# Masked attention stage: bf16 row maxima written straight into the turned matrix, a new order on VectorE and TensorE, and 2 KB transfer runs

### What is the reference?

```python
qs = _split_heads(query @ Wq + bq)          # 16 heads of 8
ks = _split_heads(key @ Wk + bk)
vs = _split_heads(value @ Wv + bv)
scores = jnp.einsum('bhqd,bhkd->bhqk', qs, ks) / jnp.sqrt(jnp.float32(D_K))
scores = jnp.where(mask[:, None, :, :] == 0, -jnp.inf, scores)
attn = jax.nn.softmax(scores, axis=-1)
x = jnp.einsum('bhqk,bhkd->bhqd', attn, vs)
x = x.transpose(0, 2, 1, 3).reshape(query.shape[0], -1, H * D_K)
return x @ Wo + bo
# caller: x = x + tanh(g_xattn[1]) * (the above, with query = layernorm(x))
```

### Which lines change?

The fills of the padded layouts move ahead of GpSimd's first rests. The maxima are written as bf16 straight into `peak_rows` by the reduction; the split into two bf16 parts (`split_peaks`) goes, with it the second half of `sel`, and the lower bound -BIG/16 is applied by VectorE when it takes the turned maxima out of PSUM (`clip_peaks`), which was a ScalarE copy (`peaks`). VectorE does `lo_o` and `residual` of sequence b-1 ahead of the third and the fourth maxima of b+1. On TensorE `turn_peaks` comes after the projections of the next sets, and `scores` waits for the turned maxima after its products of queries and keys. `q_slots` is laid out so that a partition's part of one transfer is one run of 2 KB (eight runs of 256 B before).

```diff
-        q_slots = sb("q_slots", [P, 2, HG, 2, HG, P], F16)
+        q_slots = sb("q_slots", [P, 2, HG, TILES, 2, P], F16)
@@ prep: sel
-                for n in range(2 * G):
+                for n in range(G):
...
-                                       base=-(32 * (n // 2) + 4 * (n % 2)), pattern=[[-1, HG], [0, P]],
+                                       base=-32 * n, pattern=[[-1, HG], [0, P]],
@@ first attention, gpsimd
+                pool.memset(q_slots[:, :, :, :, :, :], 0.0).then_inc(c_blank, 1)
+                pool.memset(k_groups[:, :, :, :, :], 0.0).then_inc(c_blank, 1)
+                pool.memset(v1[:, :, :, 0, :, D1:D1 + 1], 1.0).then_inc(c_blank, 1)
+                pool.memset(v1[:, :, :, 1, :, D1:D1 + 1], 0.0).then_inc(c_blank, 1)
+                pool.memset(peak_rows[:, :, :], 0.0).then_inc(c_blank, 1)
...
                 for n in range(G):
                     group(n, n % 2)
-                pool.memset(q_slots[:, :, :, :, :, :], 0.0).then_inc(c_blank, 1)
-                pool.memset(k_groups[:, :, :, :, :], 0.0).then_inc(c_blank, 1)
-                pool.memset(v1[:, :, :, 0, :, D1:D1 + 1], 1.0).then_inc(c_blank, 1)
-                pool.memset(v1[:, :, :, 1, :, D1:D1 + 1], 0.0).then_inc(c_blank, 1)
-                pool.memset(peak_rows[:, :, :], 0.0).then_inc(c_blank, 1)
@@ masked attention, sync
-                            sp.dma_start(q_slots[rows, par, :, :, h % HG, :], q_all[rows, :, :, :])\
+                            sp.dma_start(q_slots[rows, par, h % HG, :, :, :], q_all[rows, :, :, :])\
@@ scalar
-                    def peaks(a, t):
-                        act.wait_ge(c_pk_turn, a + 1)
-                        act.activation(peak1T[:, t % 2, :], ROUGH1[0][:, 0:P], ACT.Copy).then_inc(c_peakT, 1)
...
-                            if more >= 1 or j < 3:
-                                peaks(b + 1, (j + 1) % T)
...
-                    peaks(0, 0)
@@ vector
                     def maxima(a, i):
                         dve.wait_ge(c_rough, HG * a + i + 1)
-                        dve.tensor_reduce(peak1[:, :, i], ROUGH1[i % 2][:, :].rearrange("p (g k) -> p g k", k=P),
+                        ahead(dve, c_pk_turn, a)
+                        dve.tensor_reduce(peak_rows[:, :, i], ROUGH1[i % 2][:, :].rearrange("p (g k) -> p g k", k=P),
                                           AX.X, ALU.max).then_inc(c_max, 1)
-                    def split_peaks(a):
-                        dve.wait_ge(c_max, HG * a + HG)
-                        ahead(dve, c_pk_turn, a)
-                        dve.tensor_scalar(peak_rows[:, :, 0:HG], peak1[:, :, :], -BIG / 16, None, ALU.max).then_inc(c_pk_hi, 1)
-                        dve.wait_ge(c_pk_hi, a + 1)
-                        dve.scalar_tensor_tensor(out=peak_rows[:, :, HG:2 * HG], in0=peak1[:, :, :], scalar=-BIG / 16,
-                                                 in1=peak_rows[:, :, 0:HG], op0=ALU.max, op1=ALU.subtract).then_inc(c_pk, 1)
+                    def clip_peaks(a, t):
+                        dve.wait_ge(c_pk_turn, a + 1)
+                        dve.tensor_scalar(peak1T[:, t % 2, :], ROUGH1[0][:, 0:P], -BIG / 16, None, ALU.max).then_inc(c_peakT, 1)
...
                                 maxima(a, 1)
-                                maxima(a, 2)
                             if before:
                                 lo_o(b - 1)
                             if after:
-                                maxima(a, 3)
-                                split_peaks(a)
+                                maxima(a, 2)
                             if before:
                                 residual(b - 1)
+                            if after:
+                                maxima(a, 3)
+                                clip_peaks(a, (j + 1) % T)
...
                     lo_q(0)
+                    lo_k(0, 0)
                     hide_masked(0, 0)
-                    lo_k(0, 0)
@@ tensor
                     def turn_peaks(a):
-                        pe.wait_ge(c_pk, a + 1)
+                        pe.wait_ge(c_max, HG * a + HG)
...
                     def scores(b, t, par):
 
-                        pe.wait_ge(c_peakT, b + 1)
                         mask_scores(b, t, par, G - 1)
                         rows = [slice(32 * g, 32 * g + 32) for g in range(G)]
                         for ks, qs in ((0, 0), (0, 1), (1, 0)):
                             for g in range(G):
-                                pe.matmul(SCORE1[g][:, :], k_all[rows[g], par, ks, t * P:(t + 1) * P],
-                                          q_slots[rows[g], par, t, qs, :, :].rearrange("p i q -> p (i q)"),
+                                pe.matmul(SCORE1[g][:, :].rearrange("p (i q) -> p i q", q=P), k_all[rows[g], par, ks, t * P:(t + 1) * P],
+                                          q_slots[rows[g], par, :, t, qs, :],
                                           start=False, stop=False)
+                        pe.wait_ge(c_peakT, b + 1)
...
                                 mask_scores(a, at, ap, 2)
-                                turn_peaks(a)
                             if j == 0 and more >= 1:
                                 project_k(s + 1, b)
...
                                 project_q(s + 2, b)
+                            if after:
+                                turn_peaks(a)
                             times_v(b, j, par, 2)
...
                     turn(1)
-                    project_q(1)
...
                         mask_scores(0, 0, 0, g)
+                    project_q(1)
                     sets_in(pe, run)
```

More of the change, by code:

```diff
@@ L1270, in gated_layers @@
             hide = b_sb("hide", [P, 2, T, P], BF16)
-            peak1 = b_sb("peak1", [P, G, HG])
             peak1T = b_sb("peak1T", [P, 2, P], BF16)
@@ L1288, in gated_layers @@
             c_max = sem("c_max")
-            c_pk_hi = sem("c_pk_hi")
-            c_pk = sem("c_pk")
             c_pk_turn = sem("c_pk_turn")
@@ L1551, in _ @@
                         maxima(0, i)
-                    split_peaks(0)
+                    clip_peaks(0, 0)
                     sets_in(dve, run)
@@ L1599, in rough @@
                                   hide[:, par, t, :].unsqueeze(1).broadcast_to([P, G, P]), start=True, stop=False)
-                        pe.matmul(to[:, :], q_slots[:, par, t, 0, i, :],
+                        pe.matmul(to[:, :], q_slots[:, par, i, t, 0, :],
                                   k_groups[:, par, t, :, :].rearrange("p g k -> p (g k)"), start=False, stop=True)\
```

### Where does the old version spend its time?

One profiled execution on the slowest core, in us unless ns is written; L12 is line 12 of the kernel. 1 busy time (PEld: TensorE's weight loads), 2 busy tenths in 40 slices (PEclk: granted clock), 3 DMA queues, 4 the chain that ended last, 5 costly groups with the idle time before them and its releaser, 6 DMA issues. The chain is left out here.

```text
span 1174.3 us, 34972 instructions
## 1 busy us (share of the span) xinstructions
PE 993.8 (85%) x12162; PEld 689.7 (59%) x12207; DVE 870.0 (74%) x2065; ACT 679.4 (58%) x1356; POOL 596.1 (51%) x882
## 2 busy tenths in 40 slices
PE   4567999999999999874377787778767999999998
PEld 3546777877877787653144444444434666666665
DVE  6958898889889888655366667666645777777775
ACT  4535676677767767543155555555544656666664
POOL 5717555455555545517044566455662555545554
PEclk9778999999999999988588888888877999999999
DMA  9130000000000000000111000110000000000000
GB/s 251 41 82 11 11 11 11 9 10 13 9 9 13 9 9 8 4 1 0 15 15 15 10 8 11 13 15 9 8 2 1 11 1 11 9 9 9 9 9 10
DMA packets 44083, 20.92 MB, mean 18 GB/s; under 512 B 28982, under 2 KB 40556, under 8 KB 44012
## 3 DMA queue, kind: packets, MB, share of 16 engines
q1 hardware_dynamic: 42396, 18.72, 7.3%
q10 hardware_dynamic: 1616, 1.25, 0.4%
HBM read 12.61 MB, written 2.10 MB: 13 GB/s over the span
## 5 line engine op out<-in xcount | busy, mean ns | idle before, releaser
L655 POOL TENSOR_TENSOR prob_lo<-prob,prob_hi 128x512 f16<-128x512 f32 x128 | 148.2, 1158 | 186.7 <-ACT prob_hi L699 186.7
L1353 POOL TENSOR_TENSOR pr_lo<-pr,pr_hi 128x512 f16<-128x512 f32 x128 | 144.1, 1157 | 148.3 <-ACT pr_hi L1396 148.1
L1792 POOL TENSOR_TENSOR g_s<-g,g_s 128x512 f16<-128x512 f32 x128 | 145.6, 1158 | 141.5 <-ACT g_s L1825 141.5
L1924 DVE SCALAR_TENSOR_TENSOR g<-bank,cols,silu 128x512 f32<-128x512 f32 x128 | 94.0, 748 | 42.7 <-ACT silu L1818 22.9
L698 ACT ACTIVATE prob<-bank 128x512 f32<-128x512 f32 x128 | 76.4, 597 | 81.7 <-PE bank L934 71.2
L1818 ACT ACTIVATE silu<-bank,cols 128x512 f32<-128x512 f32 x128 | 86.8, 685 | 58.8 <-PE bank L117 58.3
L1395 ACT ACTIVATE pr<-bank 128x512 f32<-128x512 f32 x128 | 79.7, 622 | 49.7 <-PE bank L1626 49.7
L1478 DVE TENSOR_REDUCE peak<-bank 128x4 f32<-128x512 f32 x128 | 86.1, 690 | 27.5 <-PE bank L1600 23.2
L115 PE MATMUL bank<-xcT,qk 128*128 128x128 f16 x512 | 94.9, 223 | 9.1 <-DVE v_s L782 7.6
L1825 ACT ACTIVATE g_s<-g 128x512 f16<-128x512 f32 x128 | 80.0, 630 | 34.2 <-DVE g L1924 27.7
L115 PE MATMUL bank<-zT,up 128*128 128x512 f16 x256 | 97.8, 382 | 0.0
(11 more groups left out here) (303 smaller groups left out, 3521.3 us busy)
## 6 DMA issues: line engine op xcount, KB each, us to landing
ctx_in<-ctx SPq DMA_DIRECT2D x32, 64.0 KB, 1.8
ctxT<-xcT SPq DMA_DIRECT2D x32, 64.0 KB, 2.0
q_slots<-q_all SPq DMA_DIRECT2D x128, 16.0 KB
x_out<-acc SPq DMA_DIRECT2D x8, 256.0 KB, 2.3
w_s<-L_ffn_W SPq DMA_DIRECT2D x1, 1024.0 KB, 10.2
k_groups<-k_all SPq DMA_DIRECT2D x32, 32.0 KB, 1.9
wq_s<-L_xattn_w_q SPq DMA_DIRECT2D x1, 512.0 KB, 4.2
wk_s<-L_xattn_w_k SPq DMA_DIRECT2D x1, 512.0 KB, 5.4
```

Source lines behind the costliest of these rows:

```text
L655: pool.tensor_tensor(prob_lo[:, par, :], prob[:, par, :], prob_hi[:, par, :], ALU.subtract).then_inc(problo_done, 1)
L1353: pool.tensor_tensor(pr_lo[:, g, :], pr[:, g, :], pr_hi[:, g, :], ALU.subtract).then_inc(c_lo, 1)
L1792: pool.tensor_tensor(g_s[:, e % 2, c, 1, :], g32[:, c, :], g_s[:, e % 2, c, 0, :], ALU.subtract).then_inc(g_lo, 1)
L1924: dve.scalar_tensor_tensor(out=g32[:, c, :], in0=H3B[c][:, :], scalar=b3_col[:, C * e + c:C * e + c + 1], in1=silu[:, c, :], op0=ALU.add, ...
```

### How long did it take before?

| | before |
|---|---|
| median of 3 runs | 1178.9 us (1178.19 to 1181.0) |
| the profiled execution's own time | 1176.02 us |
| span of the profiled execution | 1174.3 us |
| busy: PE, DVE, ACT, POOL | 993.8, 870.0, 679.4, 596.1 us |
| busy in 600 to 700 us (masked attention): PE, DVE, ACT, POOL | 78.87, 68.60, 54.67, 54.10 us |
| transfers of the main queue | 42396 packets, 18.72 MB |

### What was expected?

In masked attention the prediction took TensorE as nearest the limit (78.87 us busy of 100), with its wait for the split maxima on the path. Gains of 27 + 8 + 1 = 36 us gave 1143 us, range 1124 to 1160.

### What happened to the run time?

New time over old: 0.946, so faster.

The changed kernel takes 1118.03 us (median; 1114.34 to 1118.15) against 1179.88 us of the kernel before: ratio 0.946, 95% interval 0.9437 to 0.9483.

| stretch | before | after | gained |
|---|---|---|---|
| up to the first normalization of masked attention | 559.08 | 554.50 | 4.6 |
| from there to the first `turn_peaks` | 27.94 | 26.77 | 1.2 |
| first to last `turn_peaks` (31 sequences) | 279.9 | 226.9 | 53.0 |
| from there to the end, experts included | 307.4 | 308.2 | -0.8 |

What follows compares the result with a forecast made beforehand.

Steps and rivals of the forecast that it cites:

- The wait on TensorE as the place where the change acts: Masked attention: TensorE's largest single wait, for the split maxima, is on the path; 40.1 us over 29 sequences, 1.4 each.
- The split costs 1.3 us, and most of it is given back by the residual: Masked attention, VectorE: removing the split saves about 1.3 us, but residual and statistics, 0.6 us, now precede the last maximum.
- TensorE's work for the next sets moves into the wait, and the products of queries and keys come ahead of the turned maxima: Masked attention, TensorE: 0.4 to 0.7 us of next-set work fits the wait; with the products, 0.6 to 1.1 us a sequence.
- the 27 us: Masked attention: likely gain from TensorE's new order over 31 sequences, within 20 to 34 us.
- The clock: named, priced at nothing: Masked attention, TensorE: less idle time may also lift the granted clock, 0.87 before; no time for it in the sum.
- The fills of the padded layouts: 8 us forecast: First attention, GpSimd: fills moved into 19 us of idle time before its first rests cost nothing; about 8 us gained.
- 2 KB runs and the shorter selection: 1 us forecast: Start of a stage: 2 KB runs and shorter selection matrix matter once, 1 or 2 us; 1 in the sum.
- the way to the other side that was feared: Masked attention: maxima slip over 1.5 us, strided query-slot reads slow twelve score products; stage loses 20 us, 1191; slower 0.03.

### Why the prediction had the direction right and the size wrong

1143 us was forecast, 1124 to 1160; 1118.0 us was measured, 62 us gained instead of 36, with 53 us of them (by the traces) in the sequences of masked attention, where 27 had been forecast. Two steps failed: the forecast took most of the split's 1.3 us as given back by the new order of VectorE, where taking the split away alone gave the whole 53 us; and it put the clock at nothing, where 12 to 25 us of the 53 were the clock's. What it counted on instead, TensorE's new order, gave nothing when it was made alone. That the direction came out right rests on a part of the change that it had nearly written off, and is in part luck.

**The main cause.** Between the last row maximum and the turn of the maxima stood a split of two small VectorE operations. The second reads two operands from SBUF and did not finish while GpSimd's last rest of the sequence (the fp16 rest of a group of probabilities) ran: it took 1.08 us instead of 0.17, and ended 0.02 to 0.04 us after GpSimd's fourth rest in 30 of 31 sequences. TensorE waited for it (1.4 us a sequence), and 20 times in 32 sequences its clock fell to 1.2 GHz for about 3.4 us. Removing the split alone from the kernel before gave 1125.4 us and a stage as fast as the full change. Leaving the split and cutting GpSimd's fourth rest to 16 of its 512 columns gave 1138.8 us with the split's second operation at 0.18 us: 1.42 us a sequence, 38 of the 46 us that the full change gained in the same 27 sequences. Of the 1.42 us, 0.9 is the hold itself (1.08 against 0.18); the other 0.5, by subtraction, came with it, as spells at half clock nearly ceased where the operation was cut. The Trainium skill ("GPSIMD Engine Reference", section "8. Key points") says that GpSimd shares its SBUF interfaces with VectorE, with contention for VectorE instructions in a two-port mode or with two SBUF inputs; the trace agrees for the second operation, and shows that here it is a hold to the end of GpSimd's instruction. The split's first operation, with one SBUF input, was held as well (0.85 us in the one sequence in which it met the fourth rest); whether it ran in such a mode no trace shows.

**The wait on TensorE as the place where the change acts: right.** It was the largest wait of the stage (40.1 us over 29 sequences) and is 3.3 us after.

**The split costs 1.3 us, and most of it is given back by the residual: wrong, the first step that failed.** The last maximum does follow the residual, and VectorE does wait for TensorE's output ahead of it (23.3 us in 27 sequences). But the kernel with the split away and the residual in its old place needs 226.4 us for the sequences, the changed one 226.9: the new orders together cost nothing. TensorE's turns run in that time in the changed kernel's timeline and leave 0.32 us of waiting; that this is the reason no run shows by itself. With the split put back into the changed kernel, where its second operation comes after GpSimd's fourth rest, the kernel took 1136.3 us in one run, 18 us more. And the forecast took 1.08 us as the operation's own cost and did not ask why 16 elements should take so long.

**TensorE's work for the next sets moves into the wait, and the products of queries and keys come ahead of the turned maxima, 0.6 to 1.1 us a sequence: the size of the 27 us, and not borne out.** With TensorE's order alone the kernel took 1179.9 us, no gain: the turns and projections wait for the residual, which stood behind the split. With VectorE's order beside it 1144.6 us, although the split was kept; how much of these 35 us TensorE's order has is open, as no run had VectorE's alone. Since that order puts the split where GpSimd's fourth rest ends (its second operation took 0.18 us), it takes away the same hold as removing the split does, and the gains do not add up.

**The clock: named, priced at nothing, the second step that failed.** The sum held 0 us for it. The same 3005 products needed 24.6 us less busy time after the change, and time at half clock fell from 68 to 7 us. Five useless products a sequence, put into the wait of the kernel before, took the time at half clock to 11 us and made the kernel 14 us faster, 12 us of it in the stage, with the hold as long as before. From these two, an estimate: the clock was worth between 12 and 25 of the 53 us, and the shorter waits 28 to 41, where 20 to 34 had been forecast. The Trainium skill ("TensorE: Matmul & The Clock Gate", section "HAM oscillation — how this bites in real kernels") describes a loop whose waits for transfers, of 3 to 5 us, bring the throttle back in every round. The trace agrees that pauses in a loop bring it back, with a granted clock of 0.58 after a stretch in which TensorE was busy for 2.48 of 4 us; but here no pause was longer than 1.49 us, and it came back in 20 of 32 sequences.

**The fills of the padded layouts: 8 us forecast, 4.6 in the two profiled executions.** No run had them alone; over all traces of the case the sequences of masked attention start 4 to 8 us earlier where the fills are early. The 8 us pause of ScalarE at the second sequence is gone. But the fills did not cost nothing in GpSimd's idle time. In the changed kernel (timeline, start of the first attention):

```profile
62.20 7.17 POOL L650 MEMSET q_slots<- 128x8192 f16 x1
...
63.75 5.69 DVE L758 TENSOR_SCALAR xn<-xs,mean,rstd 128x128 f32<-128x128 f32 x1
```

The normalization, 0.34 us before, ends at 69.44 us, with the fill (69.37), and GpSimd's first rest starts at 86.23 us instead of 81.97. It is the same pattern as in the main cause, an operation with an SBUF input that ends with GpSimd's instruction, and was overlooked for the same reason: idle time of GpSimd was taken as free without asking what VectorE does in it.

**2 KB runs and the shorter selection: 1 us forecast; the stage's start took 1.2 us less.** Packets of the main queue fell from 42396 to 35228. No run had the layout alone, so its part in this is open. In the sequences it is worth nothing that shows: the kernel before with both new orders and the changed kernel with the split put back, which differ by the layout, the fills and the engine that takes the turned maxima out, both took 213.7 us for the last 27. A price of the strided reads, the way to the other side that was feared, does not show: the twelve score products took 0.82 us before and 0.83 after, both at full clock.

### What carries over to other kernels?

A small VectorE operation that takes several times its shortest duration is being held: compare its end with the ends of GpSimd's operations before believing its duration, and look for it in the chain between TensorE's products. Drop it, or order it to fall where GpSimd is idle; taking its operand from PSUM may help too (the changed kernel's lower bound does, and takes 0.29 us while rests run), though no run tried that on the split; and a fill on GpSimd is not free while VectorE works from SBUF. Where a loop of TensorE shows a granted clock between its two levels, add to the price of a wait what it costs in clock: here an estimated 0.4 to 0.8 us a sequence on top of about 1 us.

### What did the runs show of the hardware that was not expected?

- The hold lasts to the end of GpSimd's instruction, however short VectorE's is: 16 elements a partition for 1.08 us behind a rest of 1.16 us, 128 elements for 5.69 us (0.34 before) behind a fill of 7.17 us. It does not take two SBUF inputs: the split's first operation and the normalization each read one tensor from SBUF (the latter beside a mean and a deviation for each partition) and were held too. Operations with an operand from PSUM were not held by a rest: in the kernel before 98 maxima began while one ran and took 0.68 to 0.70 us, and in the changed kernel 30 residuals did and took 0.29 us. Nor was the statistics operation behind the residual, which reads SBUF alone (0.29 us).
- Useless products in a pause can pay: 11.6 us more busy time of TensorE (233.45 against 221.82 us), 14 us less in all, with 11 us at half clock instead of 68.
- Pauses of at most 1.49 us, one in nearly every sequence of 9 us, were enough for 20 spells at half clock in 280 us.
